# Signs written to SBUF as bf16 and added on VectorE, the search for negative entries as a second reading on ScalarE, and all first norms ahead of the tallies

## The edit

- ScalarE writes the signs of half a unit (128 x 4 x 512) as bf16 to one of two tiles in SBUF, with no sum; it no longer reads the first units between the norms but starts after all ten square roots.
- VectorE no longer reads the ring: it adds each half's four sign tiles to four running tiles with one bf16 operation of 128 x 2048, and folds the four into one at the block's end. The waits of a slot on `tallied` go.
- ScalarE looks for negative entries in a second reading, `search`, with Relu(-x) and an accumulated sum: blocks 0, 1 and 7 in pass 0, behind each unit's signs, blocks 6 to 2 in pass 1. A slot also waits for that.
- All five groups of norms come before the first tally. TensorE sums the counts once, in the sixth block of pass 1, not at each block of pass 0.

```diff
+LATE = (6, 5, 4, 3, 2)
+    check_uses = [n for n, (p, b, _, _) in enumerate(uses) if p == (b in LATE)]
...
                         sp.wait_ge(used, before + 1)
-                        sp.wait_ge(tallied, min(before + 1, PER))
                         sp.wait_ge(signed, 2 * min(before + 1, PER))
+                        sp.wait_ge(checked, checks_until(before))
...
-            def sum_counts(b):
-                pe.wait_ge(tallied, (b + 1) * UN)
+            def sum_counts():
+                pe.wait_ge(folded, NB)
...
-                        if b > 0 and c == 16:
-                            sum_counts(b - 1)
...
                             if i == 0:
                                 tail12(0, NB - 1)
-                                sum_counts(NB - 1)
...
-                    if i == 1 and j == 0:
+                    if i == 5 and j == 0:
+                        sum_counts()
+                    if i == 7 and j == 0:
                         sum_below()
...
                 for h in range(2):
+                    if n > 0:
+                        act.wait_ge(tallied, 2 * n + h - 1)
+                    nc.scalar.activation(sgn[:, h, :, :], ring[:, uses[n][3], h * 4:h * 4 + 4, :], ACT.Sign).then_inc(signed, 1)
+
+            def search(n):
+
+                wait_unit(act, n)
+                for h in range(2):
+                    col = 2 * check_uses.index(n) + h
                     act.drain()
-                    nc.scalar.activation(PS[:, 0:4, :], ring[:, uses[n][3], h * 4:h * 4 + 4, :], ACT.Sign,
-                                         accum_out=sgn_col[:, 2 * n + h:2 * n + h + 1]).then_inc(signed, 1)
+                    ins = nc.scalar.activation(PS[:, 0:4, :], ring[:, uses[n][3], h * 4:h * 4 + 4, :], ACT.Relu, scale=-1.0,
+                                               accum_out=neg_col[:, col:col + 1])
+                ins.then_inc(checked, 1)
...
             for n in range(2 * len(GROUPS)):
                 deviations(n, GROUPS[n // 2][1] - GROUPS[n // 2][0])
-                if n % 2 == 1 and n > 3:
-                    signs((n - 5) // 2)
-            for n in range(3, PER):
+            for n in range(PER):
                 b, u = divmod(n, UN)
                 if b > 0 and u == 0:
                     save(0, b - 1)
                 signs(n)
                 if b > 0 and u == 0:
                     deviations(norms_before(0, b - 1), IT)
+                if n in check_uses:
+                    search(n)
             save(0, NB - 1)
             deviations(norms_before(0, NB - 1), IT)
             for i in range(NB):
+                for n in range(PER + i * UN, PER + (i + 1) * UN):
+                    if n in check_uses:
+                        search(n)
                 save(1, i)
                 deviations(norms_before(1, i), IT)
...
+                _, b, u, _ = uses[n]
+                for h in range(2):
+                    dve.wait_ge(signed, 2 * n + h + 1)
                     dve.drain()
-                    if u == 0 and q == 0:
-                        ins = dve.tensor_scalar(tally[:, b % 2, :], ring[:, slot, q, :], 0.0, None, ALU.is_gt)
+                    if u == 0 and h == 0:
+                        dve.tensor_copy(tally4, sgn[:, h, :, :]).then_inc(tallied, 1)
                     else:
-                        ins = dve.scalar_tensor_tensor(tally[:, b % 2, :], ring[:, slot, q, :], 0.0, tally[:, b % 2, :],
-                                                       ALU.is_gt, ALU.add)
-                ins.then_inc(tallied, 1)
+                        dve.tensor_tensor(tally4, sgn[:, h, :, :], tally4, ALU.add).then_inc(tallied, 1)
...
-            group_norms(0)
-            group_norms(1)
-            group_norms(2)
+            for g in range(len(GROUPS)):
+                group_norms(g)
```

More of the change, by code:

```diff
@@ L91, in gnn_stack, with checks_until @@
     wcols, wwidth = weight_columns()
+    check_uses = [n for n, (p, b, _, _) in enumerate(uses) if p == (b in LATE)]
+    def checks_until(n):
+        return sum(m <= n for m in check_uses)
     with ExitStack() as ctx:
@@ L121, in gnn_stack @@
         pos = sb("pos", [P, POS, BLK], F32R)
-        hT = sb("hT", [D + 2, BLK])
-        saved = sb("saved", [P, 4, BLK])
-        tally = sb("tally", [P, 2, BLK], BF16)
+        saved = sb("saved", [P, 2, BLK])
+        shared = sb("shared", [P, 4 * BLK // 2])
+        tally4 = shared[:].bitcast(BF16).rearrange("p (k n) -> p k n", n=BLK)
+        side = sb("side", [P, 4 * BLK])
+        sgn = side[:].bitcast(BF16).rearrange("p (h k n) -> p h k n", h=2, k=4)
+        saved_below = side[:, 0:2 * BLK].rearrange("p (k n) -> p k n", k=2)
+        hT = side[0:D + 2, 2 * BLK:3 * BLK]
+        tally = sb("tally", [P, NB, BLK], BF16)
         ones_bf = sb("ones_bf", [P, 1], BF16)
@@ L138, in gnn_stack @@
         wrow = sb("wrow", [P, IT, D])
-        sgn_col = sb("sgn_col", [P, 2 * PER])
-        pos_col = sb("pos_col", [P, NB])
+        neg_col = sb("neg_col", [P, 2 * PER])
         pos_n = sb("pos_n", [P, RT])
@@ L152, in gnn_stack @@
         pr = sb("pr", [P, IT, 2])
-        T1 = sb("T1", [P, IT, G3])
+        T1 = shared[:, 0:IT * G3].rearrange("p (t g) -> p t g", t=IT)
         x_loaded = [sem(f"x_loaded{i}") for i in range(2)]
@@ L163, in gnn_stack @@
         tallied = sem("tallied")
+        folded = sem("folded")
         signed = sem("signed")
+        checked = sem("checked")
         counts_summed = sem("counts_summed")
@@ L284, in tail12 @@
                 ins.then_inc(tail_ready, 1)
-            def sum_counts(b):
-                pe.wait_ge(tallied, (b + 1) * UN)
[L288 to L292, removed]
+            def sum_counts():
+                pe.wait_ge(folded, NB)
+                pe.wait_ge(prod_taken, 1)
+                for t in range(RT):
+                    b, it = divmod(t, IT)
+                    ins = pe.matmul(PS[:, REST, t:t + 1], tally[:, b, it * P:(it + 1) * P], ones_bf[:],
                                     start=True, stop=True)
@@ L435, in tail3 @@
                 pe.matmul(G[:, D:D + EV], saved[:, 1, cols], we1_sb, start=False, stop=False, skip_group_check=True)
-                pe.matmul(G[:, D:D + EV], saved[:, 2, cols], we2_sb, start=False, stop=True, skip_group_check=True)
-                pe.matmul(U1[:, G3:2 * G3], saved[:, 3, cols], v2_sb[:], start=True, stop=True)
+                pe.matmul(G[:, D:D + EV], saved_below[:, 0, cols], we2_sb, start=False, stop=True, skip_group_check=True)
+                pe.matmul(U1[:, G3:2 * G3], saved_below[:, 1, cols], v2_sb[:], start=True, stop=True)
                 pe.matmul(U1[:, 0:G3], saved[:, 0, cols], v2_sb[:], start=True, stop=True).then_inc(tail_ready, 1)
@@ L551, in pass2_below @@
                     for k, bank in ((0, ACC_A), (1, ACC_P), (2, ACC_M), (3, ACC_N)):
-                        nc.scalar.copy(saved[:, k, :], PS[:, bank, :]).then_inc(acc_saved, 1)
+                        to = saved[:, k, :] if k < 2 else saved_below[:, k - 2, :]
+                        nc.scalar.copy(to, PS[:, bank, :]).then_inc(acc_saved, 1)
                     act.wait_ge(hT_made, b + 1)
@@ L623, in tally_unit @@
             def tally_unit(n):
[L624 to L631, removed]
+                _, b, u, _ = uses[n]
+                for h in range(2):
+                    dve.wait_ge(signed, 2 * n + h + 1)
                     dve.drain()
-                    if u == 0 and q == 0:
-                        ins = dve.tensor_scalar(tally[:, b % 2, :], ring[:, slot, q, :], 0.0, None, ALU.is_gt)
-                    else:
-                        ins = dve.scalar_tensor_tensor(tally[:, b % 2, :], ring[:, slot, q, :], 0.0, tally[:, b % 2, :],
-                                                       ALU.is_gt, ALU.add)
-                ins.then_inc(tallied, 1)
+                    if u == 0 and h == 0:
+                        dve.tensor_copy(tally4, sgn[:, h, :, :]).then_inc(tallied, 1)
+                    else:
+                        dve.tensor_tensor(tally4, sgn[:, h, :, :], tally4, ALU.add).then_inc(tallied, 1)
                 if u == UN - 1:
                     dve.drain()
-                    dve.tensor_reduce(pos_col[:, b:b + 1], tally[:, b % 2, :], AX_X, ALU.add)
+                    dve.tensor_tensor(tally4[:, 0:2, :], tally4[:, 0:2, :], tally4[:, 2:4, :], ALU.add)
+                    dve.drain()
+                    dve.tensor_tensor(tally[:, b, :], tally4[:, 0, :], tally4[:, 1, :], ALU.add).then_inc(folded, 1)
             def norms_before(p, i):
@@ L684, in count_below @@
             def count_below():
-                dve.wait_ge(signed, 2 * PER)
+                dve.wait_ge(checked, PER)
                 dve.drain()
-                dve.tensor_reduce(below_p[:, 0:1], pos_col[:], AX_X, ALU.add)
-                dve.tensor_reduce(below_p[:, 1:2], sgn_col[:], AX_X, ALU.add)
+                dve.tensor_reduce(below_p[:, 1:2], neg_col[:], AX_X, ALU.max)
                 dve.drain()
```

(30 more changed lines are left out.)

## The program it belongs to

```
h = relu(layernorm(x));  x = x + (1 - 0.1*h - 0.01*sum(h * (adj @ h), axis=1))
h = relu(layernorm(x));  x = x + (adj @ h) @ W1
h = relu(layernorm(x));  x = x + adj @ (h @ W2) + b
h = relu(layernorm(x));  A = adj - diag(diag(adj))
support = [(A > 0) @ h, (A < 0) @ h]
edge = gru(support, h)
hw = h @ W_gat; hp = (A > 0) @ hw; hm = (A < 0) @ hw
e_plus = leaky([hp, hm] @ a); e_minus = leaky([hm, hp] @ a)
att = softmax(where(A > 0, e_plus, where(A < 0, e_minus, -9e15)), axis=1)
x = x + diag * edge + diag * gru((att * A) @ hw, h)
```

## The kernel as it stood

| | |
|---|---|
| time, median of 3 runs | 671.62 us (671.32 to 673.7) |
| the profiled execution | 673.29 us, span 671.2 us |
| PE / DVE / ACT busy | 593.5 (88%) / 422.2 (63%) / 188.6 (28%) us |
| tally L636, 248 of 128x512 | 171.8 us, 693 ns each |
| copies of accumulators L498, 16 | 9.4 us, 585 ns each |
| passes 0, 1, 2 end near | 270, 425, 671 us |

### One profiled run, no edit

How to read it: one execution, slowest core, us unless ns; L and a number is a source line. 1 busy time by engine, 2 the same in 40 slices (tenths; PEclk the granted TensorE clock), 3 DMA queues, 4 the chain that set the end, 5 groups by cost and what they waited for, 6 DMA issues and landing times.

```text
span 671.2 us, 6484 instructions
## 1 busy us (share of the span) xinstructions
PE 593.5 (88%) x2182; PEld 266.3 (40%) x2182; DVE 422.2 (63%) x872; ACT 188.6 (28%) x261; POOL 20.8 (3%) x46
## 2 busy tenths in 40 slices
PE   2845999999999999299987878899999999999991
PEld 0312444444444444133322222345455454554541
DVE  6888898988889888932311222446574656647444
ACT  1224647472748365100000000003121211212111
POOL 0000000000000000000000000000000101011000
PEclk9767999999999999789999999999999999999996
DMA  8953676969696760079999999187887978876000
GB/s 333 435 216 125 251 271 244 346 224 334 228 357 216 286 251 1 0 283 431 427 429 429 426 428 400 38 344 269 314 314 259 361 259 294 324 277 251 8 8 8
DMA packets 13382, 179.51 MB, mean 267 GB/s; under 512 B 1568, under 2 KB 1568, under 8 KB 2720
## 3 DMA queue, kind: packets, MB, share of 16 engines
q1 hardware_dynamic: 12960, 177.99, 68.5%
q0 software_dynamic: 384, 1.05, 0.4%
HBM read 177.98 MB, written 1.05 MB: 267 GB/s over the span
## 4 chain that ended last, share of the span: by engine, by line
PE 46%; DVE 34%; DMA 12%; issue 3%; DVEq 3%; ACT 1%; POOL 0%; ACTq 0%
DVE tally L636 24%; PE PS L401 17%; DMA ring<-in_at 11%; PE PS L421 9%; PE PS L347 9%; PE PS L370 4%; PE PS L322 2%; PE PS L376 2%; DVEq L632 1%; PE PS L382 1%; DVE st L601 1%; DVE work L599 1%; DVE work L597 1%; DVE st L593 1%; DVE H_buf L607 1%
## 5 line engine op out<-in xcount | busy, mean ns | idle before, releaser
L322 PE MATMUL PS<-ring,H_buf 128*128 128x512 f32 x512 | 232.1, 612 | 32.5 <-DVE H_buf L607 32.5
L636 DVE SCALAR_TENSOR_TENSOR tally<-ring,tally 128x512 bf16<-128x512 f32 x248 | 171.8, 693 | 18.8
L322 PEld LDWEIGHTS PS<-ring,H_buf 128*128 128x128 f32 x512 | 98.7, 196 | 154.2 <-issue 154.2
L347 PE MATMUL PS<-ring,H_buf 128*64 128x512 f32 x512 | 118.2, 607 | 16.6 <-DMA ring<-in_at 16.4
L493 ACT ACTIVATE PS<-ring 128x2048 f32<-128x2048 f32 x64 | 120.4, 1882 | 5.1
L401 PE MATMUL PS<-ring,H_buf 128*64 128x512 f32 x512 | 117.1, 599 | 1.2 <-issue 1.2
L720 DVE TENSOR_SCALAR pos<-ring 128x1024 fp32r<-128x1024 f32 x128 | 81.3, 690 | 43.8 <-PE PS L421 37.7
L347 PEld LDWEIGHTS PS<-ring,H_buf 128*64 128x64 f32 x512 | 34.7, 139 | 92.6 <-issue 59.6
L421 PE MATMUL PS<-pos,H3HL 128*128 128x512 f32 x256 | 69.4, 413 | 0.0
L668 DVE TENSOR_TENSOR X<-X,PS 128x256 f32<-128x256 f32 x8 | 3.4, 421 | 96.3 <-PE PS L282 96.3
L401 PEld LDWEIGHTS PS<-ring,H_buf 128*64 128x64 f32 x512 | 33.9, 136 | 67.4 <-issue 67.3
(11 more groups left out here) (89 smaller groups left out, 280.4 us busy)
## 6 DMA issues: line engine op xcount, KB each, us to landing
ring<-in_at SPq DMA_DIRECT2D x83, 2048.0 KB, 8.1
ring<-in_at SPq DMA_DIRECT2D x4, 512.0 KB, 7.8
out<-X POOLq DMA_DIRECT2D x8, 128.0 KB, 5.0
X<-in_x SPq DMA_DIRECT2D x1, 768.0 KB, 6.4
W<-in_weights SPq DMA_DIRECT2D x1, 756.0 KB, 14.4
X<-in_x SPq DMA_DIRECT2D x1, 256.0 KB, 3.0
```

Source lines behind the costliest of these rows:

```text
L322: ins = pe.matmul(PS[:, 4 + b % 2, :], H01[:, c, :], ring[:, slot, k, :], start=c == 0, stop=c == RT - 1)
L347: ins = pe.matmul(PS[half, 4 + i % 2, :], H2[:, c, :], ring[:, slot, q, :], start=j == 0 and q < 2, stop=j == UN - 1 and q >= UC - 2)
L636: ins = dve.scalar_tensor_tensor(tally[:, b % 2, :], ring[:, slot, q, :], 0.0, tally[:, b % 2, :], ALU.is_gt, ALU.add)
```

## On the chip

Change in run time: +2.8%.

The changed kernel takes 691.09 us (median of 4 runs, 690.55 to 692.16) against 671.74 us of the kernel before (671.32 to 673.7). The ratio is 1.0284, 95% interval 1.026 to 1.0308: slower by about 19 us. The profiled execution took 690.72 us, its span is 688.6 us. The profile before is of an execution of 673.29 us, above its median, so the two spans differ by 17.4 us only (688.6 less 671.2).

A forecast was written before the change was run, and what follows sets the result against it. The prediction took VectorE as the limit before the change and ScalarE as the new one. It summed 671.6 + 5 (first slot of pass 1 later) + 6 (pass 1), pass 2 unchanged, to 683 us, 80% range 673 to 695.

The forecast's parts named there:

- +5 at the turn of the passes: End of pass 0, block 7: its copy done near 290.5 us, pass 1's first slot free near 294, 5 us later.
- +6 forecast: Pass 1: five searched blocks of 21.6 us where the loads need 20.3, plus the first one's later start, add about 6.
- The other side: Copies not held up by searches: first release near 268, about 20 us earlier, time near 652 us; chance of faster 0.09.

## Review

### Why the prediction was right, and where it was short

The main cause of the slowdown is the place of the copies in ScalarE's list. ScalarE copies each block's accumulator for TensorE, and the change put searches of 4.1 us per unit ahead of those copies, in three of the eight blocks of pass 0 and in five of pass 1 (the searched blocks). With all searches left out the changed kernel took 645.42 us instead of 691.09. With every search made, but four copies of pass 0 placed one or two units earlier in the list, it took 668.16; with every search made, but the copies of pass 1 made by VectorE, 676.44.

**The direction and the mechanism were right.** The forecast was 683 us, 673 to 695, and slower; the measured time is 691.09. It said that ScalarE becomes the limit, that it is through block 0 near 79.5 us and that TensorE stands from about 60 until then. The copy began at 78.50, and TensorE stood 17.2 us. It forecast about 3 us more at block 2 (2.35), the end of pass 0's matmuls near 281 (279.1), the copy of block 7 done near 290.5 (286.0) and the first free slot near 294 (291.78). Most of that came from two durations of the old kernel, 1.88 us for a half unit and 0.19 for reading the accumulator, laid end to end in the order of the list.

**The step that gave +5 at the turn of the passes measured +2.5.** It put about 36 us on block 7, the last of pass 0, from its start to the end of the last search; it took 34.6 (250.82 to 285.46). Pass 0's matmuls also ended 2 us earlier than forecast. The forecast's own terms don't quite meet here: matmuls that end near 281, less the 28.3 us of a block, plus 36 and a copy of 0.6 give about 289 and not 290.5. So the copy was done 4.5 us before its forecast, but the slot came free only 2.2 us before: from the end of the copy to the free slot TensorE took 5.8 us where 3.5 were allowed, at a granted clock of 0.53 of 2.4 GHz between 286 and 292 us, after its wait. The two errors ran against each other, and part of the good hit at 294 is luck.

**The step that failed in size is pass 1: +6 forecast, +16.0 measured.** The length of a searched block was nearly right, 21.6 us forecast and 22.2 measured. But it was compared with the mean pace of the loads, 20.3 us a block, and that is not what the first blocks took before. Six units lie in the ring when pass 1 begins. In the kernel before, the first copy of an accumulator in pass 1 comes at 299.99, and the next are:

```profile
315.18 0.59 ACT L498 COPY saved<-PS 128x512 f32<-128x512 f32 x1 [9.38 <-PE PS L347]
...
330.10 0.59 ACT L498 COPY saved<-PS 128x512 f32<-128x512 f32 x1 [9.10 <-PE PS L347]
...
346.96 0.59 ACT L498 COPY saved<-PS 128x512 f32<-128x512 f32 x1 [11.06 <-PE PS L347]
...
366.54 0.59 ACT L498 COPY saved<-PS 128x512 f32<-128x512 f32 x1 [12.31 <-PE PS L347]
```

Only from there on they come every 19.6 us: the first two of the blocks that are now searched ran at TensorE's pace of 15 us, the third took 16.9. So five searched blocks took 110.9 us (302.09 to 413.00) where they had taken 86.1 (299.99 to 386.12). That is 24.8 more. The loads get ahead in the last two blocks, which now take 30.8 us instead of 39.1, and this gives 8.4 back: 24.8 less 8.4 is the 16.4 by which this stretch grew. It can't give back more, because the copy of the last searched block stands ahead of nearly two whole blocks of matmuls, which then run with no wait for a load or a copy from 413.62 to 443.72 us. With the searches of pass 1 left out the kernel took 674.27 us, 16.8 less.

**The other side, that the copies would not be held up (652 us),** is best seen in the run without searches: 645.42 us, with the first release at 262.6 where this side had put it near 268. That run also leaves the work of the searches out. The condition didn't hold in the changed kernel, since the copies did stand behind the searches.

**It is for the most part not the amount of work, and not contention.** With the four copies moved ScalarE is busy for the same 303.5 us, and 22.9 us are gone. With the copies of pass 1 given to VectorE every search is made, and 14.7 us are gone; from 345 to 400 us the loads then bring 427 GB/s with ScalarE busy 82% of the time, the same 427 as with the searches of pass 1 left out and ScalarE busy 5%. The two gains come to 37.6 of the 45.7 us that all searches cost. They were not run together, and the other 8 us or so are open: the searches also hold slots back, and with the four copies moved the first slot of pass 1 waited for the last search of pass 0.

**The gain that the change was good for was there.** VectorE's tallies had held TensorE for 12.0 us at the end of pass 0, and at its start the last norms stood behind two tally units. The first wait went and the second shrank: TensorE began the last group of norms at 48.7 us instead of 60.3. Without the searches this is worth 26.6 us. The searches took it back and 19.1 more.

### What to carry to other kernels

Before work is moved to an idle engine, look at what that engine hands to the busiest one: 28% busy says nothing about how long a 0.6 us copy will stand behind 4 us pieces in its list. Write the list out with the durations and place such hand-overs at the times when they are wanted, or give them to the engine that has just become free. Here the first gave back 22.9 us in pass 0 and the second 14.7 in pass 1; the two together were not run. And where a ring of buffers is full at a pass's start, price each block against what that block took, not against the mean pace of the loads.

### What the runs showed of the hardware

A wait costs TensorE more than its length. After three of the five waits of 3.8 to 6.4 us in pass 1 the tail matmuls took 1.97 us instead of 1.10 (1.43 and 1.23 after the other two), and the granted clock of the 20 us around the first wait was 0.83 of 2.4 GHz: for part of the stretch the engine ran at its lower level, 1.2 GHz. The kernel before waited only 1.2 us per unit for its loads, and its granted clock was 1.00 in the stretch from 360 to 400 us. In the ring of waits of pass 1 this is up to 0.9 us for a searched block, and the forecast of 21.6 us for one, where 22.2 were measured, had left it out.

```profile
310.00:330.00 20.00, 13.64 (x60) 5.48 (x58) 2.28 (x6) 14.68 (x16) 0.00 (x0) 0.83 0.96 381
```

VectorE added 128x2048 bf16 tiles in 1225 ns, while 128x512 of f32 with bf16 sums had taken 693: 2.3 times the elements per microsecond. The Trainium skill's page "VectorE: DVE Perf Modes", in its section "Side-by-side: where the cycles go for N=2048 bf16", gives about 1224 ns for its mode of two elements per cycle, and the trace agrees. The same page of the Trainium skill says, in "Why `tensor_tensor` can't do 2×_2P or 4×", that an operation on two tensors has no faster mode; no run here tried for one. ScalarE gained nothing from writing half the bytes: 1897 ns for the signs as bf16 in SBUF, 1882 for the same signs as f32 in PSUM in the kernel before.

Reading SBUF beside the loads did not slow them: 427 GB/s from 345 to 400 us with ScalarE busy 82% of the time and with ScalarE busy 5%.
